# Attention over the heads of a token: one score product for four tokens, and one batch after the other

## The edit

The two batches go one after the other: Q, K and V of batch 0, then of batch 1. The eight score blocks of batch 0 stand between the projections of batch 1, and four of the PV blocks between the last score blocks. A batch's 512 tokens lie as four groups q of 128. Q goes block-diagonally into `Qd`, which is zero elsewhere: group q's columns hold values only in the partitions of group q. K of the four groups is stacked on 64 partitions. One product with 64 contraction rows, 128 stationary columns (4 groups x 32 heads) and 32 moving columns then gives the scores of four tokens, so a block is 16 products. Token positions 0 to 63 of a group lie on partitions 0 to 63, and 64 to 127 on partitions 64 to 127; so a Q or K copy of one batch is eight DMAs with runs of 64 tokens (256 bytes) instead of two with runs of 256 tokens (1,024 bytes), and a V copy is four DMAs with runs of 128 tokens. `Qd` is used for both batches: the copy of batch 1's Q waits for the scores of batch 0.

```diff
--- before.py
+++ after.py
@@ -1185,32 +1185,36 @@
         HM = 4096
         split_h = nc.dram_tensor("heads_qkv", [3, DIM, TOK], F32, kind="Internal").ap()
 
-        QKV = [at(2 * HM * i, 2 * HM).rearrange("p (h t) -> p h t", h=HEADS) for i in range(3)]
+        TQ = HALF // 2
+        Qd = at(0, 2 * HM).rearrange("p (q h t) -> p q h t", q=4, h=HEADS)
+        Kst = [at(2 * HM + 2048 * b, 2048).rearrange("p (h t) -> p h t", h=HEADS) for b in range(BATCH)]
+        Vst = at(3 * HM, HM).rearrange("p (h t) -> p h t", h=HEADS)
         token_head = lambda off: at(off, HM).rearrange("p (t g) -> p t g", t=HALF)
-        VG = [token_head(6 * HM), token_head(2 * HM)]
-
-        PRT = [token_head(8 * HM), XT[:, :, :].rearrange("p k n -> p (k n)").rearrange("p (t g) -> p t g", t=HALF)]
-        PR = token_head(7 * HM)
-        CT = token_head(0)
-        hwv, stg = at(6 * HM, 2048), at(6 * HM + 2048, 1024).rearrange("p (r n) -> p r n", r=2)
-        hw = [w.rearrange("p (k n) -> p k n", k=KC) for w in (at(8 * HM, 2048), at(8 * HM + 2048, 2048), hwv)]
+        VG = [token_head(4 * HM), token_head(7 * HM)]
+
+        PR = token_head(5 * HM)
+        PRT = [token_head(6 * HM), XT[:, :, :].rearrange("p k n -> p (k n)").rearrange("p (t g) -> p t g", t=HALF)]
+        CT = token_head(8 * HM)
+        hw = [at(7 * HM + 2048 * i, 2048).rearrange("p (k n) -> p k n", k=KC) for i in range(3)]
+        stg = at(7 * HM + 6144, 1024).rearrange("p (r n) -> p r n", r=2)
         hmax = at(9 * HM, HALF)
         hsum = at(9 * HM + HALF, HALF)
         hb = at(9 * HM + 2 * HALF, 3 * KC)
         BT = 512 // HEADS
         NB = HALF // BT
-        HPROJ = [(i, b, mm) for i in range(3) for b in range(BATCH) for mm in range(KC)]
+        HPROJ = [(i, b, mm) for b in range(BATCH) for i in range(3) for mm in range(KC)]
         NP = len(HPROJ)
 
         def heads_order(nxt):
 
-            order = [("proj", i) for i in range(2 * NP // 3 + 3)]
-            rest_ = [("proj", i) for i in range(2 * NP // 3 + 3, NP)]
+            order = [("proj", i) for i in range(NP // 2 + 1)]
             for e in range(NB):
-                order.append(("s", e))
-                if rest_:
-                    order.append(rest_.pop(0))
-            order += [(kind, e) for kind, n0 in (("s", NB), ("pv", 0), ("ct", 0)) for e in range(n0, n0 + NB)]
+                order += [("s", e), ("proj", NP // 2 + 1 + e)]
+            order += [("proj", i) for i in range(NP // 2 + 1 + NB, NP)]
+            order += [("s", NB + e) for e in range(4)]
+            for e in range(4, NB):
+                order += [("pv", e - 4), ("s", NB + e)]
+            order += [("pv", e) for e in range(4, NB)] + [("ct", e) for e in range(NB)]
             return order + ([("next", t) for t in range(NT - LAG)] if nxt is not None else [])
 
         def heads_sp(sp):
@@ -1219,6 +1223,15 @@
             for i, w in enumerate((h_wq, h_wk, h_wv)):
                 sp.dma_start(hw[i], w.rearrange("(k p) n -> p k n", p=P)).then_inc(m["w"], DMA)
             sp.dma_start(hb, h_bias).then_inc(m["w"], DMA)
+            def copies_back(i, b):
+                for q in range(4):
+                    for g in range(1 if i == 2 else 2):
+                        t0, n = b * SEQ + q * HALF + g * TQ, HALF if i == 2 else TQ
+                        row = 32 * q + HD * (q % 2) if i == 2 else 64 * g + HD * q
+                        dst = (Qd[row:row + HD, q, :, :], Kst[b][row:row + HD, :, :], Vst[row:row + HD, :, :])[i]
+                        sp.dma_start(dst, split_h[i, :, t0:t0 + n].rearrange("(h d) t -> d h t", d=HD)
+                                     ).then_inc(m[("q_in", "k_in", "v_in")[i]], DMA)
+
             for u, (i, b, mm) in enumerate(HPROJ):
                 sp.wait_ge(m["stg"], u + 1)
                 sp.dma_start(split_h[i, mm * P:mm * P + P, b * SEQ:b * SEQ + SEQ], stg[:, u % 2, :]).then_inc(h_out[u % 2], DMA)
@@ -1226,20 +1239,29 @@
                     continue
                 for par in range(2):
                     sp.wait_ge(h_out[par], DMA * (u // 2 + 1))
-                if i == 2:
+                if i == 0 and b == 0:
                     sp.wait_ge(m["zero"], 1)
-                elif i == 0:
+                    copies_back(0, 0)
+                elif i == 1 and b == 0:
                     sp.wait_ge(xt_ready, NT * ATTN_H + NT)
-                for r in (2 * b, 2 * b + 1):
-                    row = 32 * r + (HD * (r % 2) if i == 2 else 0)
-                    sp.dma_start(QKV[i][row:row + HD, :, :],
-                                 split_h[i, :, r * 2 * HALF:(r + 1) * 2 * HALF].rearrange("(h d) t -> d h t", d=HD)
-                                 ).then_inc(m[("q_in", "k_in", "v_in")[i]], DMA)
+                    copies_back(1, 0)
+                elif i == 1:
+                    copies_back(1, 1)
+                    sp.wait_ge(m["s_ps"], NB)
+                    copies_back(0, 1)
+                elif i == 2:
+                    if b == 0:
+                        sp.wait_ge(m["zero"], 2)
+                    else:
+                        sp.wait_ge(m["vt"], 4)
+                    copies_back(2, b)
 
         def heads_pool(pool, own):
             m = hm
             pool.wait_ge(am[ATTN_M]["ring"], len(RING))
-            nc.gpsimd.memset(QKV[2][:, :, :], 0.0).then_inc(m["zero"], 1)
+            nc.gpsimd.memset(Qd[:, :, :, :], 0.0).then_inc(m["zero"], 1)
+            pool.wait_ge(xt_ready, NT * ATTN_H + NT)
+            nc.gpsimd.memset(Vst[:, :, :], 0.0).then_inc(m["zero"], 1)
             for e in range(2 * NB):
                 pool.wait_ge(m["rs"], e + 1)
                 sl = slice(e % NB * BT, e % NB * BT + BT)
@@ -1265,18 +1287,18 @@
                     last.then_inc(m["prj_ps"], 1)
                 elif kind == "s":
 
-                    if u == 0:
-                        pe.wait_ge(m["q_in"], 4 * DMA)
-                        pe.wait_ge(m["k_in"], 4 * DMA)
-                        pe.wait_ge(xt_ready, NT * ATTN_H + NT)
+                    b, g = u // NB, u % NB // 4
+                    if u % NB == 0:
+                        pe.wait_ge(m["q_in"], 8 * DMA * (b + 1))
+                        pe.wait_ge(m["k_in"], 8 * DMA * (b + 1))
                     if u >= 4:
                         pe.wait_ge(m["sub"], u - 3)
+                    rows = slice(64 * g, 64 * g + 64)
                     for j in range(BT):
-                        t = BT * u + j
-                        for r in range(4):
-                            last = nc.tensor.matmul(PS[32 * r:32 * r + 32, 4 + u % 4, j * HEADS:j * HEADS + HEADS],
-                                                    QKV[0][32 * r:32 * r + HD, :, t], QKV[1][32 * r:32 * r + HD, :, t],
-                                                    start=True, stop=True, tile_position=(32 * r, 32 * r))
+                        t = u % 4 * BT + j
+                        last = nc.tensor.matmul(PS[:, 4 + u % 4, j * HEADS:j * HEADS + HEADS],
+                                                Qd[rows, :, :, t].rearrange("p q h -> p (q h)"), Kst[b][rows, :, t],
+                                                start=True, stop=True, tile_position=(64 * g, 0))
                     last.then_inc(m["s_ps"], 1)
                 elif kind == "pv":
 
@@ -1327,7 +1349,8 @@
                 elif kind == "pv":
                     act.wait_ge(m["o_ps"], u + 1)
                     if u == 0:
-                        act.wait_ge(m["s_ps"], 2 * NB)
+                        act.wait_ge(h_out[0], DMA * NP // 2)
+                        act.wait_ge(h_out[1], DMA * NP // 2)
                     nc.scalar.copy(CT[:, u * BT:u * BT + BT, :], PS[:, u % 4, :].rearrange("p (t h) -> p t h", t=BT)
                                    ).then_inc(m["ct"], 1)
 
@@ -1337,9 +1360,9 @@
             part_of = lambda ee: slice(ee % NB * BT, ee % NB * BT + BT)
 
             def v_transposed(hf, c):
-                sl, t0 = slice(32 * c, 32 * c + 32), hf * HALF + 32 * c
+                sl = slice(32 * c, 32 * c + 32)
                 nc.vector.transpose(VG[hf][:, sl, :],
-                                    QKV[2][:, :, t0:t0 + 32].rearrange("p h t -> p t h")).then_inc(m["vt"], 1)
+                                    Vst[:, :, 32 * c:32 * c + 32].rearrange("p h t -> p t h")).then_inc(m["vt"], 1)
 
 
             for e in range(2 * NB + 3):
@@ -1358,28 +1381,23 @@
                     nc.vector.reciprocal(hsum[:, sl], hsum[:, sl]).then_inc(m["rs"], 1)
                 if e >= 3:
                     hf, sl = (e - 3) // NB, part_of(e - 3)
-                    if e - 3 == 0:
-                        dve.wait_ge(m["prj_ps"], 2 * NP // 3)
                     if e - 3 == NB:
                         dve.wait_ge(m["prj_ps"], NP)
                     dve.wait_ge(m["p"], e - 2)
                     nc.vector.transpose(PRT[hf][:, sl, :], PR[:, sl, :]).then_inc(m["pt"], 1)
-                if e == NB + 2:
-                    dve.wait_ge(m["prj_ps"], NP)
```

(21 more changed lines are left out.)

## The computation

```python
def _layernorm(x, axis=-1, eps=1e-05):
    ...
def _L1_attn_b_ref(hidden_states, wq, bq, wk, bk, wv, bv, wl, bl):
    ...
    q = (hidden_states @ wq.T + bq).reshape(B, S, H, D)
    k = (hidden_states @ wk.T + bk).reshape(B, S, H, D)
    v = (hidden_states @ wv.T + bv).reshape(B, S, H, D)
    latent = hidden_states @ wl.T + bl
    scores = jnp.einsum('bshd,bstd->bsht', q, k) / np.sqrt(D).astype(np.float32)
    probs = jax.nn.softmax(scores, axis=-1)
    context = jnp.einsum('bsht,bstd->bshd', probs, v).reshape(B, S, E)
    return context
...
x = L0_attn_a_x
x = x + _L0_attn_a_ref(_layernorm(x, axis=-1), ...)
x = x + _L0_ffn_ref(_layernorm(x, axis=-1), ...)
x = x + _L0_attn_b_ref(_layernorm(x, axis=-1), ...)
x = x + _L0_ffn_ref(_layernorm(x, axis=-1), ...)
x = x + _L1_attn_a_ref(_layernorm(x, axis=-1), ...)
x = x + _L1_ffn_ref(_layernorm(x, axis=-1), ...)
x = x + _L1_attn_b_ref(_layernorm(x, axis=-1), ...)
x = x + _L1_ffn_ref(_layernorm(x, axis=-1), ...)
return x
```

## Baseline

| | before |
|---|---|
| time, median of 3 | 1565.76 us (1564.05 to 1569.86) |
| profiled execution, its time | 1570.47 us |
| its span | 1568.7 us |
| mean granted TensorE clock | 0.894 |
| PE busy | 1305.1 us (83%) |
| VectorE busy | 1004.4 us (64%) |
| ScalarE busy | 520.7 us (33%) |
| GpSimd busy | 765.8 us (49%) |

### One profiled run, no edit

How to read it: one execution, slowest core, us unless ns; L and a number is a source line. 1 busy time by engine, 2 the same in 40 slices (tenths; PEclk the granted TensorE clock), 3 DMA queues, 4 the chain that set the end, 5 groups by cost and what they waited for, 6 DMA issues and landing times.

```text
span 1568.7 us, 20799 instructions
## 1 busy us (share of the span) xinstructions
PE 1305.1 (83%) x8212; PEld 625.9 (40%) x8212; DVE 1004.4 (64%) x1289; ACT 520.7 (33%) x918; POOL 765.8 (49%) x826
## 2 busy tenths in 40 slices
PE   7899999995587879974877889789999988967558
PEld 3545535431232324421333335335455344435454
DVE  3477743577999996569999975444777344004843
ACT  2056543115444441045444421011664511111111
POOL 5344334202999995019999973142443353001203
PEclk9999999996798989967898999898999999977558
DMA  6560001115000000141000012045200020855001
GB/s 191 160 148 3 2 2 28 59 47 222 8 7 14 7 14 14 34 169 68 7 14 7 1 31 55 0 110 121 51 3 3 2 81 26 125 101 73 4 3 54
DMA packets 75232, 81.10 MB, mean 52 GB/s; under 512 B 12192, under 2 KB 62752, under 8 KB 72960
## 3 DMA queue, kind: packets, MB, share of 16 engines
q1 hardware_dynamic: 73600, 79.38, 20.0%
q0 software_dynamic: 1536, 0.40, 0.1%
HBM read 62.79 MB, written 16.58 MB: 51 GB/s over the span
## 4 chain that ended last, share of the span: by engine, by line
PE 49%; POOL 26%; DVE 13%; issue 6%; DMA 3%; ACT 3%; SPq 0%; DVEq 0%; ACTq 0%; POOLq 0%
POOL arena L1066 11%; POOL Wg L1066 5%; PE PS L319 5%; PE PS L395 5%; PE PS L351 4%; POOL arena L1038 4%; PE PS L382 4%; PE PS L919 4%; PE PS L898 3%; PE PS L751 3%; PE PS L1263 3%; PE PS L629 3%; DMA heads_qkv<-arena 2%; POOL Wg L1038 2%; PE PS L423 2%
## 5 line engine op out<-in xcount | busy, mean ns | idle before, releaser
L497 DVE TENSOR_REDUCE nmf<-PS 128x1 f32<-128x384 f32 (+3 forms) x352 | 203.6, 635 | 42.2 <-PE PS L353 42.1
L469 ACT ACTIVATE arena<-PS 128x1024 f32<-128x1024 f32 (+3 forms) x256 | 172.3, 707 | 146.2 <-PE PS L382 145.8
L949 PE MATMUL PS<-arena,ident 128*128 128x512 f32 x336 | 175.0, 658 | 49.0 <-POOL arena L1038 49.0
L1066 POOL TENSOR_TENSOR arena<-arena 128x1024 f32<-128x1024 f32 x84 | 195.7, 2351 | 2.2 <-DVE arena L1141 1.4
L587 POOL TENSOR_SCALAR_AFFINE_SELECT arena<-arena 128x256 f32<-128x256 f32 x256 | 103.0, 408 | 174.3 <-ACT arena L469 155.6
L1019 ACT ACTIVATE PS<-arena 128x511 f32<-128x511 f32 x256 | 165.7, 679 | 49.9 <-DVE arena L1152 30.0
L949 PE MATMUL PS<-Wg,ident 128*128 128x512 f32 x176 | 100.9, 716 | 75.0 <-DVE Wg L1156 39.9
L351 PE MATMUL PS<-arena 96*128 96x384 bf16 (+3 forms) x512 | 130.8, 305 | 9.9 <-DVE arena L488 5.2
L1152 DVE TENSOR_TENSOR_SCAN PS<-PS,arena 128x1024 f32<-128x1024 f32 x54 | 123.3, 2284 | 10.1 <-POOL arena L1066 9.2
L949 PEld LDWEIGHTS PS<-arena,ident 128*128 128x128 f32 x336 | 68.7, 211 | 148.0 <-issue 78.9
L898 PE MATMUL PS<-XT,arena 128*128 128x512 f32 x256 | 125.7, 607 | 0.0
(11 more groups left out here) (175 smaller groups left out, 2317.9 us busy)
## 6 DMA issues: line engine op xcount, KB each, us to landing
arena<-bc_dram SPq DMA_DIRECT2D x16, 1024.0 KB, 12.1
arena<-in_m_win SPq DMA_DIRECT2D x32, 256.0 KB, 2.7
split_q<-arena SPq DMA_DIRECT2D x48, 128.0 KB
arena<-split_q SPq DMA_DIRECT2D x16, 384.0 KB, 4.8
heads_qkv<-arena SPq DMA_DIRECT2D x24, 256.0 KB, 2.3
arena<-heads_qkv SPq DMA_DIRECT2D x12, 512.0 KB, 9.8
arena<-split_q SPq DMA_DIRECT2D x16, 256.0 KB, 5.6
X<-in_x SPq DMA_DIRECT2D x4, 512.0 KB, 5.7
```

The lines of the kernel that those rows point to most:

```text
L469: nc.scalar.activation(PT[:, v % 2, 2 * pair:2 * pair + 2, 0:w], PS[:, 2 + u % 2 * 2:4 + u % 2 * 2, 0:w], ACT.Exp, scale=SCALE).then_inc(m ...
L497: nc.vector.tensor_reduce(nmf[:, g % 2, qt, h:h + n], PS[:, ABANKS[a % NA], 0:n * (qt + 1) * P].rearrange("p (h n) -> p h n", h=n), AX.X, ...
L949: last = nc.tensor.matmul(PS[:, 4 + k % 2, :], ident[:, :], chunk_buffer(q)[:, e, :], start=False, stop=c == NCH - 1 and e == 1)
L1066: nc.gpsimd.tensor_tensor(chunk_buffer(q), dtu[:, k % 2, :].unsqueeze(1).broadcast_to([P, 2, SEQ]), Bbc[:, 2 * c:2 * c + 2, :], ALU.mult). ...
```

## Expected

Bound first by the queue writing projections out and copying them back, then by TensorE at a low clock, with VectorE's softmax behind. PV 16 us early, less 8 us for copies, gave 8 us less: 1557.5 us, range 1542 to 1578.

## On the chip

Change in run time: +4.2%.

The changed kernel takes 1632.60 us (median of 4, 1630.96 to 1637.26) against 1567.81 us of the kernel before (its three executions of the table above and one more): ratio 1.0425, 95% interval 1.0405 to 1.0445. It is 65 us slower; 1557.5 us had been forecast.

What follows compares the result with a forecast made beforehand.

Steps and rivals of the forecast that it cites:

- the term for a score block: Score products on TensorE: cut from 1,024 to 256, a block takes 3 us, gap included, against 2.52 and a 1.48 gap.
- Eight pairs of a score block and a projection: After the first score near 1364 us: eight pairs, projections 6.50 us each at a low clock, end near 1413 us.
- the 8 us set aside for copies: Q and K copies in 256-byte packets: 2 us allowed per copy on four copies of the path, 8 us back.
- Where the first score starts: First scores wait for the second copy, not the fourth: near 1364 us instead of 1394.49.
- the fear of the forecast: Rival on copies: 256-byte packets cost 80 ns, a copy 20 us, 32 us lost, near 1581; slower by over 0.5%: 0.22.
- The worth of the new order: End of the stage: V of batch 1 back near 1456, TensorE's remaining 44 us, PV ends near 1501, 16 us early.

## Afterwards

### Why the prediction was wrong

The forecast was 1557.5 us, faster by 0.5%, with a range of 1542 to 1578. The kernel took 1632.6 us, slower by a ratio of 1.0425.

**Main cause.** The kernel before made a token's four score products in four different groups of 32 array rows (partitions 0, 32, 64, 96), and these ran side by side: 128 recorded matmuls in 2.45 us, 19 ns each. A product with as many columns takes 76 ns when products follow each other in one group (measured with one narrow product per token; it has 64 rows where the old ones have 16). The change stacks all four tokens into one group of 64 rows. There is then one product at a time, 239 ns per record, and a score block of 16 token positions takes 7.64 us instead of 2.45 and a gap. Four runs show that the group of rows decides, not the count or the width. Splitting the wide product into four narrow ones in the same 64 rows left a block at 7.1 us (1652.8 us in all). The same four products in two groups of 32 rows took 3.8 us a block (1580.1 us). In all four groups of rows, they were busy for 36.3 us in sixteen blocks, 2.3 each (1576.2 us). Wide products alternating between both halves of the partitions came to 3.82 us a block (1585.3 us), although each kept its 64 rows and 128 columns.

**The step that failed** is the term for a score block: 3 us, gap included, "since a wider weight load eats most of what fewer instructions give". It set four times fewer products against four times more columns, and left out that the old ones ran four at a time. It measured 7.64 us. Over 16 blocks the term was short by 16 x 4.64 = 74 us. That the forecast was short by 75 is luck, because other parts of its sum were off too and nearly cancelled.

The largest was a slip. Eight pairs of a score block and a projection were to last from 1364 to 1413 us, 49 us, but the forecast's own terms, 3 us a block and 6.50 a projection, make 76. With 76 it would have come to some 1585 us, slower than before and outside its range. Measured were 94.0 us for seven pairs (1362.03 to 1456.04), with projections of 5.8. The other way went the eighth block, which ran beside the copies of K and Q, and the 8 us set aside for copies.

**Why 239 ns.** Two limits lie close together. With the 128 stationary floats read from neighbouring addresses instead of 256 bytes apart, a record fell to 115 ns where the granted clock was 1.00, and to 215 ns where it was 0.50 (1604.4 us in all, 28 us of the 65 back). Read with the step of 256 bytes it is 239 at both. So at 2.4 GHz the strided fetch is the limit, about 1.87 ns a column, and at 1.2 GHz load and product in the one group are nearly as slow by themselves; which of the two sets the 215 ns no run separates. The kernel before had a step of 1,024 bytes and wasn't held up by it, with 32 columns in each of four groups. The Trainium skill (SBUF — State Buffer, the note on cachelines under "Door 1: The DMA port swizzle") says that an access which leaves its 16-byte line pays a penalty, and that four fp32 is how far one strides for free. The step from 115 to 239 ns agrees with it. The Trainium skill (TensorE: Matmul & The Clock Gate, "Part 3: Packing small matmuls — row/col tiling") says that a weight load overlaps a running matmul only when the group of rows differs. The 7.1 us in one group against 3.8 in two fit that, but the "only" isn't borne out: the wide products all use one group from 1481 to 1511 us, and of 30.2 us both weight loads (30.05) and matmuls (30.19) are recorded as busy throughout.

**The clock** added some 10 us to it. Within the first block of score matmuls, of 32 moving columns each, the granted clock fell from 1.00 to 0.50, although PE shows busy throughout, and the projections between blocks then took 5.2 to 6.0 us instead of 3.6 at the full clock: 103.4 us for all projections, against 93.2 in the kernel before and 91.5 with the narrow single product.

**Where the first score starts** was right in the number: near 1364 us was forecast, and it was 1362.03. It was to wait for the second copy; in the profile TensorE went from its projections straight to it, and waited for no copy. With neighbouring columns it started at 1365.91, when the copy had landed, so the two lie close.

**The copies** were the fear of the forecast (256-byte packets of 80 ns, 32 us lost), and 2 us a copy was allowed for them. Neither came. From the first issue to the last landing, the sixteen DMAs of batch 1's K and Q took 22.2 us (1458.84 to 1481.04), 11.1 a copy. The row of 12.02 us which the forecast took for a copy is a store (`heads_qkv<-arena`), issued right behind a copy and landing with it, so the size was about right: the last K copy of the kernel before was issued at 1382.27 us and released the first score at 1394.49, 12.2 us. The issue of that copy, and the DMAs of the changed kernel from 1459 to 1481 us:

```profile
1382.27 0.85 SPq L1235 DMA_DIRECT2D arena<-heads_qkv  x2
```
```profile
DMA packets 8672, 2.52 MB, mean 115 GB/s; under 512 B 8464, under 2 KB 8464, under 8 KB 8672
...
arena<-heads_qkv SPq DMA_DIRECT2D x16, 128.0 KB, 8.3
```

**The worth of the new order**, forecast as PV ending 16 us early, stands only in part. With one narrow product per token (a quarter of the scores, 512 records) the kernel took 1549.3 us, 17.5 below the kernel before, measured once. With all scores computed and all four groups of rows at work, it took 1576.2 us, 0.6% above (1.0040 to 1.0081). Most of the difference lies in gaps in which TensorE waits for nothing recorded, 23.6 us ahead of score matmuls against 0.2. One of 9.19 us fell while V was being copied in; the kernel before has one of 6.96 us that also began while V was being copied. The profile lists instruction fetches among the DMA queues, one packet within each of these two gaps, so they may be waits for instructions behind the copy. That fits but wasn't tried. The order has a price of its own too: with one PV block between two of the last score blocks, each of four PV blocks waited some 3 us for VectorE, 11.8 us in all in the changed kernel and as much with the narrow single product.

### What to carry to other kernels

Before small matmuls are merged into a larger one, count how many of them run side by side. Here products in different groups of 32 rows did, while products in the same group overlapped little, even in different columns (56 ns each, against 76 for one by itself). Divide a group's time per block by its records: 19 ns between starts, with 253 ns shown for one record, says that the records overlap, and that a merge must beat 19 ns, not 253. And look at the step between the elements of the stationary operand: 128 floats 256 bytes apart cost 239 ns a record where neighbours cost 115.

### What the hardware showed that was not expected

- A strided fetch of the stationary operand has a rate of its own: 239 ns for 128 columns at granted clocks of 1.00 and 0.50 alike.
- Packets of 256 bytes from HBM into 16 partitions cost no more per byte than packets of 1,024: 11.1 us per copy of 1 MB against 12.2.
- TensorE, shown busy without a gap, was granted half its clock (0.50) within the first block of score matmuls.
- With four narrow products per token in one group of rows, a VectorE subtraction that reads PSUM took 19.73 us while TensorE made 512 records of score matmuls on end, against 0.69 with the wide product. The cause is open.
